# Recurrent experts: tanh of the cell ahead of the output gate's sigmoid on ScalarE

## The edit

ScalarE now forms the tanh of the cell after the first two gate functions (and the weight splits that go with them), as soon as VectorE has the product i*g, and only then waits for the third bank and forms the output gate's sigmoid. The sum of semaphore counts is the same, so VectorE and TensorE are untouched.

```diff
@@ -740,15 +740,17 @@
-                    for c, f in ((0, ACT.Sigmoid), (1, ACT.Tanh), (2, ACT.Sigmoid)):
+                    for c, f in ((0, ACT.Sigmoid), (1, ACT.Tanh)):
                         act.wait_ge(*run.used(run.chunk("in", e, c)))
                         act.activation(act3[:, c, :], B[2 + c][:, :], f).then_inc(run.gates, 1)
-                        if followed and c < 2:
+                        if followed:
                             more_cuts(run.chunk("in", e + 1, c), run.chunk("in", e + 1, c) + 1)
-                        if e + 1 < E and c < 2:
+                        if e + 1 < E:
                             cuts(run.chunk("in", e, c) + SPL + 1)
                     act.wait_ge(run.h_ok, 2 * e + 1)
                     act.activation(act3[:, 1, :], act3[:, 0, :], ACT.Tanh).then_inc(run.gates, 1)
+                    act.wait_ge(*run.used(run.chunk("in", e, 2)))
+                    act.activation(act3[:, 2, :], B[4][:, :], ACT.Sigmoid).then_inc(run.gates, 1)
```

## The program it belongs to

```
gates = xt @ Wi + b            # h is zero
i, f, g, o = split(gates, 4)
c = sigmoid(i) * tanh(g)       # the old c is zero
h = sigmoid(o) * tanh(c)
y = h @ Wo + bo                # weighted by the router, summed over two experts
```

## Baseline

| | value |
|---|---|
| median of 3 runs | 480.96 us |
| profiled execution, its own time | 481.92 us |
| profiled execution, span | 480.1 us |
| TensorE busy | 443.1 us (92%) |
| VectorE busy | 397.9 us (83%) |
| ScalarE busy | 281.6 us (59%) |
| chain that ended last, by engine | PE 70%, DVE 14%, DMA 7%, ACT 4%, issue 3% |
| sigmoid and tanh out of the banks (line 745) | 30 instructions, 17.9 us busy |
| tanh of the cell (line 751) | 10 instructions, median 622 ns |

### Its profile

The page is one execution under the profiler, slowest core; times in us unless marked ns, Lnnn a source line. Parts: engine busy times, 40 slices in busy tenths (PEclk is TensorE's granted clock), DMA queues, the critical chain, the costliest instruction groups (busy, mean ns, idle before and its releaser), DMA issues.

```text
span 480.1 us, 6137 instructions
## 1 busy us (share of the span) xinstructions
PE 443.1 (92%) x2208; PEld 354.5 (74%) x2208; DVE 397.9 (83%) x645; ACT 281.6 (59%) x306; POOL 104.4 (22%) x128
## 2 busy tenths in 40 slices
PE   3989899999999988899999998988999999999795
PEld 2655578888887868587899987656788888887674
DVE  8989768988989774777999888887798998979754
ACT  3245348787777753533444346345887888849541
POOL 5641000110010031157876200020001111000300
PEclk9999789999999997899999999979899999999797
DMA  7931545999998836788777244134789999967701
GB/s 251 305 130 44 186 173 211 348 335 360 358 367 311 339 148 253 286 303 296 203 201 248 72 156 155 41 137 175 284 297 348 342 404 363 364 226 289 281 2 45
DMA packets 25780, 115.67 MB, mean 241 GB/s; under 512 B 7036, under 2 KB 7708, under 8 KB 14864
## 3 DMA queue, kind: packets, MB, share of 16 engines
q1 hardware_dynamic: 18400, 93.90, 53.1%
q0 software_dynamic: 7056, 21.26, 13.4%
q10 hardware_dynamic: 288, 0.03, 0.1%
HBM read 108.63 MB, written 6.55 MB: 240 GB/s over the span
## 4 chain that ended last, share of the span: by engine, by line
PE 70%; DVE 14%; DMA 7%; ACT 4%; issue 3%; POOL 1%; DVEq 0%; ACTq 0%; SPq 0%; POOLq 0%
PE bank L1507 14%; PE bank L1508 14%; PE bank L1512 14%; PE bank L1883 3%; PE bank L1885 3%; PE bank L1500 3%; PE bank L1501 2%; PE bank L1502 2%; PE bank L1521 2%; PE bank L1772 2%; PE bank L1710 2%; DVE wlo L930 2%; DMA gath<-node_rows,src_i 2%; DMA raw<-in_weights_dram 2%; DMA y_tok<-y_rows,row_i 1%
## 5 line engine op out<-in xcount | busy, mean ns | idle before, releaser
L930 DVE TENSOR_TENSOR wlo<-raw,whi 128x2048 fp32r<-128x2048 f32 x73 | 165.3, 2287 | 19.5 <-ACT whi L675 18.7
L675 ACT ACTIVATE whi<-raw 128x2048 fp32r<-128x2048 f32 x73 | 137.6, 1914 | 11.0 <-PE bank L1852 6.4
L1507 PE MATMUL bank<-whi,xe_hi 128*128 128x512 f32 x192 | 79.1, 412 | 1.9 <-ACT xe_hi L704 1.4
L1508 PE MATMUL bank<-wlo,xe_hi 128*128 128x512 f32 x192 | 77.7, 405 | 0.0
L1512 PE MATMUL bank<-whi,xe_lo 128*128 128x512 f32 x192 | 52.6, 395 | 0.0
L1507 PE MATMUL bank<-whi,hT_hi 128*128 128x512 f32 (+1 forms) x124 | 50.2, 408 | 2.1 <-ACT hT_hi L732 2.1
L1508 PE MATMUL bank<-wlo,hT_hi 128*128 128x512 f32 (+1 forms) x124 | 48.4, 394 | 0.0
L617 POOL DMA_INDIRECT xg<-node_rows,idx x12 | 11.8, 985 | 160.8 <-DVE idx L1193 160.8
L650 POOL DMA_INDIRECT gath<-node_rows,src_i x34 | 42.0, 1234 | 14.9 <-DVE mp L1424 9.5
L1507 PEld LDWEIGHTS bank<-whi,xe_hi 128*128 128x128 f32 x192 | 37.1, 193 | 10.9 <-ACT xe_hi L704 1.9
L1508 PEld LDWEIGHTS bank<-wlo,xe_hi 128*128 128x128 f32 x192 | 37.2, 194 | 8.1
(11 more groups left out here) (307 smaller groups left out, 858.2 us busy)
## 6 DMA issues: line engine op xcount, KB each, us to landing
raw<-in_weights_dram SPq DMA_DIRECT2D x85, 1024.0 KB, 6.5
y_rows<-y_sb POOLq DMA_DIRECT2D x16, 256.0 KB, 6.0
ea<-in_ea_dram SPq DMA_DIRECT2D x8, 256.0 KB
node_rows<-xn POOLq DMA_DIRECT2D x4, 256.0 KB, 2.6
gath<-node_rows,src_i POOLq DMA_INDIRECT x34
x<-in_x_dram SPq DMA_DIRECT2D x1, 512.0 KB, 4.0
gw<-in_L_ffn_gw_dram SPq DMA_DIRECT2D x1, 512.0 KB, 10.6
node_rows<-A_sb POOLq DMA_DIRECT2D x2, 256.0 KB, 4.7
```

The lines of the kernel that those rows point to most:

```text
L675: act.activation(whi[n % SPL][:, :, :], raw[n % RAW][:, :, :], ACT.Copy).then_inc(hi_cut, 1)
L930: dve.tensor_tensor(wlo[n % SPL][:, :, :], raw[n % RAW][:, :, :], whi[n % SPL][:, :, :].bitcast(f32), ALU.subtract).then_inc(lo_cut, 1)
L1507: pe.matmul(ps, xh[:, blocks + k, :], whi[w % SPL][:, k, cs], start=first and k == 0, stop=False)
L1508: pe.matmul(ps, xh[:, blocks + k, :], wlo[w % SPL][:, k, cs], start=False, stop=False)
```

## A guess before measuring

TensorE was taken to bound the recurrent stage; -0.5 us at the first expert and -0.5 us in the last block sum to -1.0 us, from 480.96 to 479.9 us, range 478.3 to 480.9.

## Timing with the edit

The kernel now needs 0.53% less time.

The kernel after took 479.12 us in the median of 20 executions, 481.59 us before, also of 20. The ratio is 0.9947 with a 95% interval of 0.9924 to 0.9970, that is 2.5 us less (1.4 to 3.7 us). Single executions scatter much more than that: 476.0 to 483.1 us after, 478.8 to 484.6 us before.

A forecast was written before the change was run, and what follows sets the result against it.

The forecast's parts named there:

- The serial terms, -0.5 us at each end: First expert and last block: tanh formed ahead leaves the path, shrinking TensorE's waits of 1.94 and 1.01 us by 0.5 each.
- The clock, left out of the sum: After the first expert's wait: a shorter gap might spare the half clock until 341 us, worth up to 1.7 us more.
- The rival with the sign the other way: Earlier transposes start the half clock where more matmuls lie: about 2.5 us lost, ending near 482.5 us; chance of slower 0.07.
- The covered experts cost nothing because the output product hides ScalarE's order: In most of ten gate sequences, some 3 us of the previous expert's output matmuls precede the transposes, hiding ScalarE's order.
- The first 0.5 us reaches the end: First expert's gain persists: no TensorE wait above 0.24 us until the ninth block, whose transfer is released by TensorE-following low parts.
- the prediction's rival that transfers alone set their time: Ninth block: if transfers, not TensorE, time the weights at 446.35, only the last 0.5 us stays; no separate chance given.
- The ninth block gives nothing: Longest wait, no gain: both functions queue on ScalarE behind a high part whose weights land at 446.35, whatever their order.

## Afterwards

### Why the prediction was right or wrong

The prediction was 479.9 us, 1.0 us less than before, in a range of 478.3 to 480.9 us. Measured were 479.12 us and a difference of 2.5 us (1.4 to 3.7 us). The side and the range held; the size was too small, and one step missed outright. That the time fell into the range is partly luck, because two terms that the sum did not have, 3.1 us of clock and 1.2 us lost elsewhere, pull against each other.

The main cause of the gain is the same at two places, the first recurrent expert and the last block, where TensorE waits for the gate functions with nothing to do. There the tanh of the cell left the serial way, and the shorter wait kept TensorE at 2.4 GHz afterwards. The first wait went from 1.94 to 1.41 us, and the matmuls behind it to the next bias matmul from 4.84 to 3.27 us; the last wait went from 1.01 to 0.49 us, and the way from the last transposes to the end from 11.69 to 10.17 us. That is 1.0 us of serial time and 3.1 us of clock.

**The serial terms, -0.5 us at each end.** Right: 0.53 and 0.52 us.

**The clock, left out of the sum.** Here lies the mis-sizing. The prediction named the half clock behind the first wait as an extra worth "up to 1.7 us", and gave it no part of the sum; behind the last wait it forecast nothing. It was there at both places, 1.57 us and 1.5 us. That the idle time was the cause is shown by two kernels that kept the old order of ScalarE and only put spare matmuls into the wait: filled at the first expert, the matmuls behind took 3.29 us instead of 4.84; filled in the last block, the way to the end took 10.17 us instead of 11.69. In eight traces the half clock followed every unfilled wait of 1.94 us at the first expert and of 1.01 us in the last block, and none that was shortened by the 0.5 us or filled. The rival with the sign the other way, a half-clock stretch that begins where more matmuls lie, was in none of them.

**The covered experts cost nothing because the output product hides ScalarE's order.** These are the experts with an output product between their gates and their transposes, and this step failed. The order is hidden from TensorE's wait on h, but ScalarE also has the high parts of the weights in its queue. With tanh ahead they are ready earlier, VectorE's low part (a subtraction) then starts before GpSimd issues the gather of expert 6 instead of after it, and the issue takes 2.8 instead of 0.97 us, so TensorE waits 0.5 to 0.7 us for the rows. It took 2.8 us in both traces with the new order at that expert and 0.97 us in the six others, one of them with the new order at both ends only. That VectorE holds GpSimd up is argued from the start and end times; no run took the subtraction away. With the new order in the covered blocks alone the kernel was slower, ratio 1.0037 (1.0001 to 1.0073), and the covered experts took 90.30 instead of 89.29 us. In the whole change they took 90.48 us, so 1.2 us are given back there, about 0.7 of them in the step of this gather and 0.3 in the part described next.

**The first 0.5 us reaches the end.** Only in part: what is gained at the first expert is partly lost again in the covered ones. With the new order there alone, or the wait there filled, they took 0.3 to 0.7 us longer (89.58 to 90.01 us) than the 89.2 to 89.3 us of the three traces with everything as before up to the last block. Of this, 0.3 us lie in one place: from the second expert's first bias matmul to its transposes it took 9.98 to 10.01 us in these three traces and in that of the whole change, and 9.72 to 9.74 us in the four others; why is open. The rest lies where the third gather took 3.14 instead of 0.94 us: the rows came 0.3 to 0.4 us late for TensorE in two of the three traces, and in the third, with the new order at both ends, the same 3.14 us cost nothing. What was gained passed the next wait: the weights for the ninth block landed at 444.88 instead of 446.35 us, 1.47 us earlier, with the eighth expert's transposes 1.35 us earlier, so the prediction's rival that transfers alone set their time is not what happened.

**The ninth block gives nothing.** Right. Its wait was 2.18 us before and 2.04 after, and 1.10 to 2.15 us in the other six traces with either order. Both functions stand behind the high part whose weights come late.

The sum of the terms is -1.0 of serial time, -3.1 of clock, +1.2 in the covered experts: -2.9 us, inside the measured interval. The 4.7 us between the two profiled spans contain 1.2 us behind the ninth block's wait and 0.4 us ahead of the change, which are not its doing. How often the half clock at the two ends is spared over many executions was seen in one profile for each kernel only. The granted clock averaged over each execution points the same way: its mean was 0.975 in the 20 executions after, and 0.970 and 0.972 in the 34 and 18 of the kernel before that were measured with the experiments, each to about 0.001 or 0.002. The 3.1 us alone would make it 0.006 by an estimate (6.2 us at half clock in 480 us). These means are in line with a gain that most executions have, and do not show it for each. The ratios of the kernels with one part alone (first expert 0.9971, last block 0.9979, filled waits 0.9979 and 1.0007) have intervals of 0.3 to 0.4% to either side, so their times do not show the parts; the traces do.

### What to carry to other kernels

Cost an exposed wait of TensorE as its length and the clock behind it: here half a microsecond off a wait of 1.0 or 1.9 us was worth 2 us, and spare matmuls in the wait kept the clock just as well. A reordering that is hidden on the bottleneck engine still moves everything behind it in the same queue; look at what the engines fed by it start earlier, and what that will meet. Where executions scatter by 1% and the effect is 0.5%, measure the stretch between two marks in several traces: behind the first wait it repeated within 0.02 us, the way to the end within 0.13 us at full clock and 0.41 us with the half clock, where the whole time needed twenty executions.

### What the runs showed of the hardware

- An idle time of 1.94 us between dense matmuls was followed by the half clock in four of four traces, one of 1.41 us in none of three. In the last block 1.01 us of idle time, and 0.69 us more right behind the transposes, brought it in four of four, and 0.49 us with the same 0.69 us in none of three.
- GpSimd's issue of one gather took 0.97 us when it began 0.20 us before VectorE's subtraction of 128x2048 (2.29 us), and 2.8 us when it began 0.32 us after it. Each of the seven issues of 2.8 or 3.14 us in the eight traces ended 0.81 to 0.85 us after the subtraction beside it had ended. When the gather led by only 0.04 us it took 0.94 us in the trace of the kernel before and 3.14 us with the new order at the first expert alone, here with 365.44 for the gather and 365.48 for the subtraction in the timeline:

```profile
365.44 3.14 POOL L617 DMA_INDIRECT xg<-node_rows,idx  x1 [12.15 <-DVE idx L1199]
365.48 2.29 DVE L936 TENSOR_TENSOR wlo<-raw,whi 128x2048 fp32r<-128x2048 f32 x1
```

  With a lead of 0.03 to 0.04 us it took 0.94 us in three traces and 3.14 us in five, and with a lead of 0.19 us or more never over 1.11 us. At the short distance the outcome cannot be read from the start times.
- Two activations in a row, 128x512, start 0.47 to 0.54 us apart, mostly 0.49 or 0.50, though each row says 0.58 to 0.63 us; the serial gain, 0.53 and 0.52 us, was nearer to the distance than to the row.
